# A two-block decoder on one core: the rotary halves by a shuffle, the cross attentions' tail by halves of the heads, and a new table of due times

## The chip, the cores and the metric

The kernel runs on one core of a Trainium2 chip. The metric is the device time of one execution in microseconds (us); smaller is better. TensorE, VectorE (DVE), ScalarE (ACT), GpSimd (POOL) and SyncE (SP, which issues DMAs) each work through a queue of their own in order, and wait for each other on semaphores.

## The reference

Eight sequences of 256 tokens and 256 channels go through two decoder blocks, everything in float32. With `norm` for a layer normalisation without weights:

```
x = norm(x + attention(x))                    # stage a0: one head of 256
x = norm(x + cross_attention(x, ctx, mask))   # stage x0: 16 heads of 16, 77 keys
x = norm(x + mlp(x))                          # stage f: 256 -> 1024 -> 256, piecewise-linear gelu, quantised
x = norm(x + linear_attention(x))             # stage l: 8 heads of 32, exp features, causal
x = norm(x + cross_attention(x, ctx, mask))   # stage x1: 16 heads of 16, 77 keys
x = norm(ffn(x))                              # stage m, and the experts
# ffn: h = layernorm(x), causal convolution of 3 taps over the tokens, q, k, v = h @ attn_w
#   q = q*cos + rotate_half(q)*sin, k the same, with rotate_half(x) = concat([-x2, x1]) in each head of 16
#   x = x + softmax(mask(q k^T / 4)) v @ proj_w
#   x = x + expert(layernorm(x)), one of 4 experts for each token
```

## The kernel before

The first part of the program keeps x of all eight sequences in SBUF, turned (channels on partitions), and takes one sequence ("batch" b below) at a time through a stage. Everything of one batch in flight (PSUM `ps`, the scratch `big`, `qT`, `kz`, `rden`, `R`, ...) exists twice, for even and odd b. The second part, routing and the experts, is the same in both kernels.

Each engine's program is a list of small steps. A step waits on its semaphores, issues some instructions and signals. The order of the steps on every engine comes from one table, `DUE`: for each stage a pace and a due time for each step. A step of batch b is due at its own time plus b times the pace, and `in_order` sorts all steps of an engine by that number. The numbers do nothing else: no time is waited for.

The steps that matter here, with their lines in the profile:

- Cross attentions x0 and x1. q, v: the products for queries and values (L384, L555). d0, d1: VectorE takes the row maxima (L1306; in x1 a mask is added first, L1304) of the scores m0, m1 (L578). mt, mc: negated maxima are turned on TensorE (L595) and copied (L1333). st0, st1: turned scores, 8 heads each, all four banks of PSUM (L611, L616). e0, e1: their exponentials on ScalarE (x0: L997 from PSUM; x1: L1006 from SBUF, after the masks k0, k1 on VectorE, L1341). pv: weighted sums, and by a product with ones the denominators, for 16 heads (L638). rd: 1/denominator as exp(-ln) (L1021, L1022). oT: the division (L1352). y: output product (L384). r, sq, ss, rs, x: residual add (L1273), square (L932), sums (L390), rstd (L943, L945), normalised x (L1283).
- Linear attention l. mp: two products, maps of q and k (L384). ft: four exponential features (L1084 to L1088). s0, s1, ma, mb, lo: masked scores. val: values (L734). sq1, sqs, rm: square (L1105), sums by head (L742), rms (L1110, L1111).
- Last attention m. ss, rs, cv: sums, rstd (L1125, L1126) and the convolution on VectorE (L1456 to L1467). Four products make queries and keys: with the weights (k, q) and with weights whose halves of each head are swapped (kt, qt). GpSimd makes the swapped weights once. VectorE multiplies the straight ones with cos and the swapped ones with sin and adds (L1479 to L1496). p0 to p2: scores for the maxima d0 to d2 (L1323). t0 to t2: turned scores (L840, L847, L851), e0 to e2 their exponentials (L1013). n2, ro: second layer normalisation and router logits (L1522 to L1534), kz: keys masked for even and odd heads (L1139).

PSUM is full: each half of `ps` has four banks. In the cross attentions before, values stand in bank 0 and queries in 3, the 16 heads' sums in bank 0, denominators in 1, y in 2.

## Time and profile before

| | before |
|---|---|
| median of 3 runs | 1288.92 us (1288.84 to 1292.93) |
| profiled execution, its own time | 1283.7 us |
| its span in the profile | 1281.9 us |
| TensorE busy | 1100.2 us, 86% |
| VectorE busy | 645.0 us, 50% |
| ScalarE busy | 464.0 us, 36% |
| mean granted clock of TensorE | 0.927 |

The stages follow one another with some overlap. By the first ScalarE step of each batch, one stage's first and last batch start at: x0 119.5 and 251.4 us, f 273.9 and 418.9, l 445.7 and 548.3, x1 565.7 and 687.7, m 716.8 and 930.3. The shares of the whole span are means over six stages with different limits, so the rows to read are those of one batch in the middle of each.

### The profile page before, as it was taken

To read this page: it belongs to the slowest core of one execution; us is meant where nothing else is said; L and a number is where in the kernel's file an instruction comes from. 1 tells how busy PE (TensorE), PEld (TensorE's weight loads), DVE (VectorE), ACT (ScalarE), POOL (GpSimd) and SP (SyncE) were. 2 spreads that over 40 slices of the span, in tenths; PEclk is the share of its full clock that TensorE was granted. 3 is DMA by queue.
4 is the path that set the end of the run, shared out by engine and by line. 5 is a ranking of instruction groups with operands and counts; after the bars stand their busy time and mean duration, and the time that the engine had idled before them with its cause. 6 is when DMAs were issued, how large, how long until landed. Compare 5 with 4: busy or idle time off the path is not lost. (4 is left out here: it accounts for less than half of the span.)

```text
span 1281.9 us, 20750 instructions
## 1 busy us (share of the span) xinstructions
PE 1100.2 (86%) x8578; PEld 771.7 (60%) x8579; DVE 645.0 (50%) x1047; ACT 464.0 (36%) x701; POOL 119.5 (9%) x218
## 2 busy tenths in 40 slices
PE   7997898978887899987887879999997449999995
PEld 6885565657676667754554556666664326566663
DVE  3444223248988733446777456666665322223221
ACT  2332434457675635443444323333332101111110
POOL 0000000000000000001000000000000012433342
PEclk9998978798998899998998799999998669999998
DMA  9300000000000000000000030000000250101110
GB/s 284 104 1 1 2 1 2 1 1 1 1 1 0 1 1 2 1 9 6 7 4 2 28 137 18 18 18 18 18 18 18 77 186 25 29 29 33 37 37 16
DMA packets 29515, 38.03 MB, mean 30 GB/s; under 512 B 8528, under 2 KB 25916, under 8 KB 28413
## 3 DMA queue, kind: packets, MB, share of 16 engines
q1 hardware_dynamic: 24477, 26.65, 6.3%
q0 software_dynamic: 2736, 7.08, 1.8%
q10 hardware_dynamic: 2224, 3.15, 0.7%
q8 instruction: 62, 1.02, 0.3%
q14 instruction: 16, 0.13, 0.0%
HBM read 30.58 MB, written 6.68 MB: 29 GB/s over the span
## 5 line engine op out<-in xcount | busy, mean ns | idle before, releaser
L1806 PE MATMUL ps<-w_up,hT 128*128 x304 | 135.3, 598 | 0.6 <-ACT hT L1840 0.6
L1806 PEld LDWEIGHTS ps<-w_up,hT 128*128 128x128 f32 x304 | 56.9, 192 | 65.6 <-issue 65.4
L1942 DVE TENSOR_TENSOR hid<-ps,silu 128x1024 f32<-128x1024 f32 x19 | 23.3, 1225 | 123.0 <-ACT silu L1849 123.0
L384 PE MATMUL ps<-big,w_up 128*128 128x256 f32 x320 | 76.8, 385 | 0.8 <-ACT big L908 0.8
L384 PE MATMUL ps<-XT,w_up 128*128 128x256 f32 x256 | 64.3, 401 | 12.3 <-ACT big L1006 10.5
L638 PE MATMUL ps<-big,vexp 77*32 77x256 f32 (+2 forms) x1024 | 58.2, 376 | 18.1 <-ACT big L997 9.3
L1815 PE MATMUL ps<-w_down,hidT 128*128 x304 | 70.4, 385 | 2.9 <-DVE hidT L1936 2.9
L1815 PEld LDWEIGHTS ps<-w_down,hidT 128*128 128x128 f32 x304 | 58.8, 194 | 19.0 <-issue 11.7
L664 PE MATMUL ps<-XT,w_up 128*128 128x256 f32 x256 | 64.3, 408 | 6.0 <-ACT rstd L945 5.4
L384 PE MATMUL ps<-oT,w_up 128*128 128x256 f32 x192 | 60.7, 471 | 8.8 <-DVE oT L1352 8.2
L1352 DVE TENSOR_TENSOR oT<-ps,rden 128x512 f32<-128x512 f32 x24 | 16.6, 692 | 101.0 <-ACT rden L1022 101.0
L384 PEld LDWEIGHTS ps<-big,w_up 128*128 128x128 f32 x320 | 59.0, 190 | 12.6 <-issue 4.4
L1323 DVE TENSOR_REDUCE mx<-ps 128x8 f32<-128x2048 f32 (+1 forms) x24 | 54.9, 2290 | 21.6 <-PE ps L823 20.7
L384 PEld LDWEIGHTS ps<-XT,w_up 128*128 128x128 f32 x256 | 49.0, 198 | 25.5 <-issue 19.2
L1849 ACT ACTIVATE silu<-ps 128x1024 f32<-128x1024 f32 x19 | 19.5, 1024 | 121.9 <-PE ps L1806 121.9
L638 PE MATMUL ps<-big,cf 77*32 77x256 f32 (+2 forms) x1024 | 63.3, 398 | 0.0
L664 PEld LDWEIGHTS ps<-XT,w_up 128*128 128x128 f32 x256 | 52.6, 208 | 17.4 <-issue 6.1
L678 PE MATMUL ps<-big,w_up 128*128 128x256 f32 x256 | 60.2, 389 | 0.8 <-DVE big L1398 0.8
L376 PE MATMUL ps<-w_up,big 128*128 128x256 f32 x192 | 49.9, 406 | 12.7 <-DVE big L1259 6.9
L1021 ACT ACTIVATE rden<-ps 128x512 f32<-128x512 f32 x24 | 14.3, 597 | 128.1 <-PE ps L638 128.1
L1013 ACT ACTIVATE big<-ps 128x2048 f32<-128x2048 f32 x24 | 45.1, 1879 | 41.8 <-PE ps L851 41.3
L384 PEld LDWEIGHTS ps<-oT,w_up 128*128 128x128 f32 x192 | 43.6, 236 | 22.7 <-DVE oT L1352 14.0
(254 smaller groups left out, 2052.7 us busy)
## 6 DMA issues: line engine op xcount, KB each, us to landing
w_up<-in_e_up SPq DMA_DIRECT2D x7, 1024.0 KB, 10.8
XT<-in_x SPq DMA_DIRECT2D x8, 256.0 KB, 5.4
w_up<-in_f_w SPq DMA_DIRECT2D x2, 1024.0 KB, 8.5
residual_rows<-big SPq DMA_DIRECT2D x8, 256.0 KB, 2.1
h_rows<-big SPq DMA_DIRECT2D x8, 256.0 KB, 2.1
w_down<-in_e_down SPq DMA_DIRECT2D x2, 1024.0 KB, 13.3
w_down<-in_e_down ACTq DMA_DIRECT2D x2, 1024.0 KB, 17.3
w_up<-in_e_up ACTq DMA_DIRECT2D x1, 1024.0 KB, 14.9
```

What stands on the lines that cost most here:

```text
L376: last = pe.matmul(dst[:, tt, :], lhs[:, kt, tt * P:tt * P + P], rhs[:, kt, :], start=kt == 0, stop=kt == KT - 1)
L384: last = pe.matmul(dst[:, m, :], weight[:, kt, m * P:m * P + P], rhs[:, kt, :], start=kt == 0, stop=kt == KT - 1)
L638: last = pe.matmul(ps[j][32 * g:32 * g + 32, o + first:o + S], lhs, p, start=i == 0, stop=i == len(todo) - 1)
L664: last = pe.matmul(ps[j][:, S * m:S * m + S], wt["f_w1"][:, kt, P * m:P * m + P], XT[:, b, kt, :], start=kt == 0, stop=kt == KT - 1)
L678: last = pe.matmul(bank(j, e)[:, 0:S], wt["f_w2"][:, m, e * P:e * P + P], hidden[:, m, :], start=m == 0, stop=m == FF0 // P - 1)
L1013: act.activation(part(j, 2048 * i, 2048), ps[j][:, :], ACT.Exp, scale=HD ** -0.5)\
L1323: dve.tensor_reduce(dst, src, AX, ALU.max).then_inc(sem(f"m_max{i}"), 1)
L1352: dve.tensor_tensor(oT[j][:, :], bank(j, 0), rden[j][:, :], ALU.mult).then_inc(sem("att_oT"), 1)
L1806: mm = pe.matmul(ps[0][:, 512 * c:512 * c + 512], hT[:, kt, :], w_up[:, kt, bass.ds(e * (2 * FFE) + 512 * c, 512)], start=kt == 0, stop=kt ...
L1815: mm = pe.matmul(ps[1][:, 1536:1536 + D], hidT[:, P * m:P * m + P], w_down[:, m, bass.ds(e * D, D)], start=m == 0, stop=m == FFE // P - 1)
L1849: act.activation(silu[:, :], ps[0][:, 0:FFE], ACT.Silu).then_inc(sem("silu"), 1)
L1942: dve.tensor_tensor(hid[:, :], ps[0][:, FFE:2 * FFE], silu[:, :], ALU.mult).then_inc(sem("expert_hidden"), 1)
```

## The change

1. Rotary: the kt and qt products and their weights are gone. VectorE multiplies a product with sin (the table has its signs swapped to suit) and with cos, moves the sin part by a shuffle between partitions (swap of the halves of each head of 16) and adds. The query product stands in bank 3 and no longer waits for the values to leave bank 0; the first scores p0 wait for that instead.
2. Cross attentions: in x0 the second exponential is two instructions of 1024 columns. In both, weighted sums with denominators go in two halves of eight heads, each half with banks of its own (0 and 1, 2 and 3). Values move to bank 2 and y to bank 0. Inverse and division go by halves too.
3. All due times and paces are new, those of the stages whose code is unchanged too.

```diff
-    "m": (12.653, {"sq": 369.7, "rs": 371.84, "cv": 372.11, "ss": 372.85, "v": 374.06, "kt": 374.69,
...
+    "m": (55.162, {"experts": 2435.464, "stor": 2435.474, "sq": 2447.437, "rs": 2453.049, "cv": 2461.356,
...
+            def cross_weigh(s, half):
+                def step(b):
+                    j = b % 2
+                    pe.wait_ge(sem(f"att_exp{half}"), nth(ATT[s], b))
+                    if half == 0:
+                        pe.wait_ge(sem("x0_exp1_low" if s == "x0" else "x1_masked1"), b + 1)
                     for den in range(2):
...
+                        for par in range(2):
+                            for g in range(4):
+                                h = 8 * half + 2 * g + par
+                                lhs = onesexp[0:C, par, :] if den else vexp[j][0:C, 0, 32 * h:32 * h + 32]
+                                last = pe.matmul(bank(j, 2 * half + den)[32 * g:32 * g + 32, 0:S], lhs, probs[j][0:C, h, :],
+                                                 start=par == 0, stop=par == 1)
+                    last.then_inc(sem("att_weighed" if half else "x_weighed0"), 1)
...
-            def m_kt(b):
-            def m_qt(b):
...
             def m_q(b):
                 j = b % 2
-                pe.wait_ge(sem("att_v"), nth(ATT["m"], b))
-                turned_product(bank2(j, 0), wt["m_q"], conv[j]).then_inc(sem("q_product"), 1)
+                pe.wait_ge(sem("m_conv"), b + 1)
+                turned_product(bank2(j, 3), wt["m_q"], conv[j]).then_inc(sem("q_product"), 1)
...
                         pe.wait_ge(sem("m_kz"), b + 1)
+                        pe.wait_ge(sem("att_v"), nth(ATT["m"], b))
...
-            def x0_exp(t):
+            def x0_exp(t, low, n):
...
+                    o = 512 * low
+                    act.activation(part(j, 2048 * t + o, 512 * n)[0:C, :], ps[j][0:C, o:o + 512 * n], ACT.Exp,
+                                   bias=col("bk4", b)[0:C, :], scale=HD ** -0.5)\
+                        .then_inc(sem(f"att_exp{t}" if low + n == 4 else "x0_exp1_low"), 1)
...
+            def cross_inverse(s, half):
+                def step(b):
+                    j = b % 2
+                    act.wait_ge(sem("att_weighed" if half else "x_weighed0"), nth(ATT[s], b))
+                    r = half2(rden[j])[:, half, :]
+                    link(act.activation(r, bank(j, 2 * half + 1)[:, 0:S], ACT.Ln))
+                    act.activation(r, r, ACT.Exp, scale=-1.0).then_inc(sem("att_rden" if half else "x_rden0"), 1)
...
+            swap = [i ^ (HD // 2) for i in range(32)]
+
+            def rotary(dst, product, cosine, sine, moved):
+                link(dve.tensor_tensor(sine, product, both(const("sin")), ALU.mult))
+                dve.tensor_tensor(cosine, product, both(const("cos")), ALU.mult)
+                link(dve.stream_shuffle(moved, sine, swap))
+                return dve.tensor_tensor(dst, cosine, moved, ALU.add)
```

TensorE in the middle of the last attention, before: the products for values, swapped keys, (turned maxima of the batch before in `ps1`), swapped queries, first turned scores, straight keys.

```order
L376 MATMUL ps0<-w_up,big0 128x256 x4
L384 MATMUL ps0<-big0,w_up 128x256 x4
L595 MATMUL ps1<-cb,mn1 128x128 x2
L384 MATMUL ps0<-big0,w_up 128x256 x4
L840 MATMUL ps1<-cb 128x512 x4
L847 MATMUL ps1<-qT1,kz1 128x256 x4
L851 MATMUL ps1<-mT1,cb 128x256 x4
L847 MATMUL ps1<-qT1,kz1 128x256 x4
L851 MATMUL ps1<-mT1,cb 128x256 x4
L384 MATMUL ps0<-big0,w_up 128x256 x4
```

The same place now; the first product is the query's, the second the output product y of the batch two before.

```order
L389 MATMUL ps0<-big0,w_up 128x256 x4
L381 MATMUL ps0<-w_up,oT0 128x256 x4
L600 MATMUL ps1<-cb,mn1 128x128 x2
L845 MATMUL ps1<-cb 128x512 x4
L852 MATMUL ps1<-qT1,kz1 128x256 x4
L856 MATMUL ps1<-mT1,cb 128x256 x4
L852 MATMUL ps1<-qT1,kz1 128x256 x4
L856 MATMUL ps1<-mT1,cb 128x256 x4
L389 MATMUL ps0<-big0,w_up 128x256 x4
```

Two products are gone, and no product stands between the turned maxima (L600) and the first turned scores (L845) any more.

ScalarE in the linear attention, before: square of the residual, four features of batch b, square of the values of b-1, then rstd of b-2 and the rms of b-1.

```order
L932 ACTIVATE rden1<-R1 128x512
L1084 ACTIVATE big1<-ps1,cols 128x512
L1085 ACTIVATE big1<-ps1,cols 128x512
L1087 ACTIVATE big1<-ps1,cols 128x512
L1088 ACTIVATE big1<-ps1,cols 128x512
L1105 ACTIVATE big0<-ps0 128x512
L943 ACTIVATE rstd1<-ps1,cf 128x256
L945 ACTIVATE rstd1<-rstd1 128x256
L1110 ACTIVATE rden0<-ps0,cf 128x512
```

And now.

```order
L937 ACTIVATE rden1<-R1 128x512
L948 ACTIVATE rstd1<-ps1,cf 128x256
L950 ACTIVATE rstd1<-rstd1 128x256
L1099 ACTIVATE big1<-ps1,cols 128x512
L1100 ACTIVATE big1<-ps1,cols 128x512
L1102 ACTIVATE big1<-ps1,cols 128x512
L1103 ACTIVATE big1<-ps1,cols 128x512
L1120 ACTIVATE big0<-ps0 128x512
L1125 ACTIVATE rden0<-ps0,cf 128x512
```

The rstd pair moved from behind the square L1105 (now L1120) to ahead of the features. On TensorE its sums, which stood behind val, now stand right behind mp.

ScalarE in the second cross attention, before: inverse of b-2's denominators, query copy, square, mask, values, rstd, then both exponentials in a row.

```order
L1022 ACTIVATE rden0<-rden0 128x512
L975 ACTIVATE qT0<-ps0,cols 128x256 x2
L932 ACTIVATE rden0<-R0 128x512
L1029 ACTIVATE big0<-ps0 77x256
L988 ACTIVATE vexp0<-ps0 77x8x16 x2
L943 ACTIVATE rstd0<-ps0,cf 128x256
L945 ACTIVATE rstd0<-rstd0 128x256
L1006 ACTIVATE big1<-big1 77x2048 x2
L1021 ACTIVATE rden1<-ps1 128x512
```

And now, from the second exponential of one batch to the query copy of the next.

```order
L1014 ACTIVATE big1<-big1 77x2048
L1030 ACTIVATE rden1<-ps1 128x256
L1031 ACTIVATE rden1<-rden1 128x256
L1030 ACTIVATE rden1<-ps1 128x256
L1031 ACTIVATE rden1<-rden1 128x256
L937 ACTIVATE rden1<-R1 128x512
L1014 ACTIVATE big0<-big0 77x2048
L993 ACTIVATE vexp1<-ps1 77x8x16 x2
L948 ACTIVATE rstd1<-ps1,cf 128x256
L950 ACTIVATE rstd1<-rstd1 128x256
L1044 ACTIVATE big1<-ps1 77x256
L980 ACTIVATE qT1<-ps1,cols 128x256 x2
```

The first exponential of a batch (L1014 on `big0`) moved ahead of the next batch's values, rstd, mask and query copy, and the inverses come by halves.

## Rows read from the trace of the kernel before

**Rows 1.** The page, part 1: busy us, share of the span, instructions.

```profile
PE 1100.2 (86%) x8578; PEld 771.7 (60%) x8579; DVE 645.0 (50%) x1047; ACT 464.0 (36%) x701; POOL 119.5 (9%) x218
```

**Rows 2.** Stretches, their length, each engine's busy time, clock, DMA: a0, x0, f, l, x1, m.

```profile
60.50:71.30 10.80, 10.80 (x54) 9.51 (x53) 4.47 (x12) 4.22 (x10) 0.00 (x0) 1.00 0.00 2
197.55:215.47 17.92, 15.34 (x190) 10.82 (x193) 6.07 (x14) 7.55 (x10) 0.78 (x2) 0.90 0.01 2
215.47:235.62 20.15, 18.37 (x190) 12.43 (x193) 5.68 (x11) 7.55 (x10) 2.07 (x8) 0.75 0.00 1
345.27:364.93 19.66, 16.34 (x72) 13.43 (x72) 18.55 (x23) 14.19 (x20) 0.00 (x0) 1.00 0.00 0
386.11:408.62 22.51, 18.93 (x72) 15.54 (x72) 18.73 (x23) 14.30 (x20) 0.00 (x0) 0.85 0.00 0
528.65:542.77 14.12, 13.81 (x136) 10.48 (x135) 5.28 (x9) 6.88 (x13) 0.00 (x0) 1.00 0.00 1
664.49:681.70 17.21, 14.09 (x173) 9.15 (x173) 13.16 (x15) 7.78 (x13) 1.07 (x3) 1.00 0.01 2
846.74:878.78 32.04, 30.52 (x344) 20.82 (x342) 22.38 (x48) 11.14 (x15) 1.27 (x1) 1.00 0.05 18
...
119.49:251.44 131.95, 117.27 (x1243) 80.55 (x1244) 38.08 (x64) 49.89 (x66) 7.01 (x20) 0.82 0.01 1
```

**Rows 3.** Timeline, last attention, TensorE: start, busy, work, [idle before, releaser].

```profile
850.27 1.99 PE L376 MATMUL ps<-w_up,big 128*128 128x256 f32 x8 [0.81 <-DVE big L1467]
...
852.10 1.89 PE L384 MATMUL ps<-big,w_up 128*128 128x256 f32 x8
...
853.94 1.95 PE L384 MATMUL ps<-big,w_up 128*128 128x256 f32 x8
...
855.72 1.03 PE L840 MATMUL ps<-cb 128*128 128x512 bf16 x4
...
868.92 2.81 PE L638 MATMUL ps<-big,vexp 128*32 128x256 f32 x64 [0.61 <-ACT big L1013]
...
874.85 1.14 PE L819 MATMUL ps<-kz,qT 32*128 32x512 f32 x8
```

**Rows 4.** The same stretch, VectorE and ScalarE.

```profile
862.77 0.69 DVE L1484 TENSOR_TENSOR big<-ps,cf 128x512 f32<-128x512 f32 x1
...
864.96 1.33 ACT L1139 ACTIVATE kz<-big,cf 128x512 f32<-128x512 f32 x2 [0.68 <-DVE big L1490]
...
868.35 2.29 DVE L1323 TENSOR_REDUCE mx<-ps 128x8 f32<-128x2048 f32 x1 [2.10 <-PE ps L823]
```

**Rows 5.** Timeline of the first cross attention: exponential, weighted sums, output product, query product.

```profile
195.35 1.96 ACT L997 ACTIVATE big<-ps,cols 77x2048 f32<-77x2048 f32 x1 [0.33 <-PE ps L616]
...
197.46 1.93 PE L638 MATMUL ps<-big,vexp 77*32 77x256 f32 x32 [1.31 <-ACT big L997]
...
203.31 3.64 PE L384 MATMUL ps<-oT,w_up 128*128 128x256 f32 x8 [1.27 <-DVE oT L1352]
...
209.12 1.99 PE L384 MATMUL ps<-XT,w_up 128*128 128x256 f32 x8
```

**Rows 6.** Timeline of the linear attention, ScalarE.

```profile
521.73 0.70 ACT L1088 ACTIVATE big<-ps,cols 128x512 f32<-128x512 f32 x1
...
523.25 0.60 ACT L1105 ACTIVATE big<-ps 128x512 f32<-128x512 f32 x1 [0.83 <-PE ps L734]
```

**Rows 7.** Timeline of the second cross attention, VectorE and ScalarE.

```profile
658.56 2.29 DVE L1341 TENSOR_TENSOR big<-ps,big 77x2048 f32<-77x2048 f32 x1 [1.41 <-PE ps L616]
...
659.62 0.47 ACT L943 ACTIVATE rstd<-ps,cf 128x256 f32<-128x256 f32 x1 [1.21 <-PE ps L390]
...
660.88 3.71 ACT L1006 ACTIVATE big<-big 77x2048 f32<-77x2048 f32 x2 [0.34 <-DVE big L1341]
...
663.13 1.44 DVE L1306 TENSOR_REDUCE mx<-big 128x16 f32<-128x1232 f32 x1
```

More of the change, by code:

```diff
@@ L316, in part_one @@
         squares = [part(j, 0, 512) for j in two]
-        straight, turned, keys, straight_q, turned_q = ([part(j, 512 * i, 512, 2) for j in two] for i in range(5))
+        straight, turned, moved, keys, straight_q, turned_q, moved_q = ([part(j, 512 * i, 512, 2) for j in two]
+                                                                       for i in range(7))
         probs1 = [part(j, 4096, 2048, H) for j in two]
@@ new lines, in step, with m_weigh @@
+                    last.then_inc(sem("att_weighed" if half else "x_weighed0"), 1)
+                return step
+            def m_weigh(b):
+                j = b % 2
+                pe.wait_ge(sem("att_exp0"), nth(ATT["m"], b))
+                pe.wait_ge(sem("att_exp1"), nth(ATT["m"], b))
+                pe.wait_ge(sem("att_exp2"), b + 1)
+                for den in range(2):
+                    for half in range(2):
+                        todo = [(par, kb) for kb in range(2) for par in range(2)]
+                        for i, (par, kb) in enumerate(todo):
+                            for g in range(4):
+                                h = 8 * half + 2 * g + par
+                                lhs = onesexp[:, par, :] if den else vexp[j][:, kb, 32 * h:32 * h + 32]
+                                p = probs1[j][:, 4 * g + 2 * half + par, :] if kb else probs[j][:, h, :]
+                                o = 512 * den + S * half
+                                last = pe.matmul(ps[j][32 * g:32 * g + 32, o + P * kb:o + S], lhs, p,
+                                                 start=i == 0, stop=i == len(todo) - 1)
+                last.then_inc(sem("att_weighed"), 1)
@@ L1488, in m_rope_k @@
                 dve.wait_ge(sem("m_k_product"), b + 1)
-                link(dve.tensor_tensor(straight[j], bank2(j, 2), both(const("cos")), ALU.mult))
-                dve.tensor_tensor(keys[j], straight[j], turned[j], ALU.add).then_inc(sem("m_keys"), 1)
+                if b >= 2:
+                    dve.wait_ge(sem("att_weighed"), nth(ATT["m"], b - 2))
+                rotary(keys[j], bank2(j, 2), straight[j], turned[j], moved[j]).then_inc(sem("m_keys"), 1)
             def m_rope_q(b):
@@ L1494, in m_rope_q @@
                 dve.wait_ge(sem("q_product"), nth(Q["m"], b))
[L1495 to L1496 removed]
+                if b >= 2:
+                    dve.wait_ge(sem("att_weighed"), nth(ATT["m"], b - 2))
+                rotary(qT[j][:, :, :], bank2(j, 3), straight_q[j], turned_q[j], moved_q[j]).then_inc(sem("m_q"), 1)
             def m_sum(b):
```

131 lines of the change are left out of this document (44 added, 87 removed), and 56 rows, old and new, of the table DUE.

## The prediction

> **What bounds the kernel now.** I read the page first, then the busy time by stretches, then one batch of each stage as a timeline, with the waits in it. TensorE is busy for 1100.2 of 1281.9 us [rows 1], but the stages have different limits, and [rows 2] has one batch of each. The first attention has TensorE busy for all of its 10.80 us. The first cross attention takes 17.92 to 20.15 us a batch: TensorE 15.3 to 18.4, VectorE under 6.1. Its granted clock is 0.90 in the one and 0.75 in the other. The feed-forward stage takes 19.66 us at clock 1.00 and 22.51 at 0.85; VectorE is busy 18.6 in either, so VectorE sets it, and what TensorE loses to the clock arrives late. The linear attention is TensorE's (13.81 of 14.12). The second cross attention takes 17.21 with no engine full (14.09 and 13.16): a chain through four engines. The last attention is TensorE's (30.52 of 32.04, clock 1.00). What follows it, routing and experts, is unchanged.
>
> Every sequence of steps comes from DUE, and nearly all of DUE is replaced. So the change has to be priced as five new cycles, each by the trace's own durations. In each I walked one batch through the new order until the start of the next one came out at the same distance, and checked the method on the old orders.
>
> **Last attention.** Removed: the two turned products of a batch. They are the rows at 852.10 and 853.94, and the starts around them are 1.8 us apart [rows 3]. The queue has nothing else in that place, so 32.04 - 3.6 = 28.4. Then the waits. The 0.81 us in front of the values product goes [rows 3]: conv is now covered by the weighted sums, 5.3 us from 868.92 on. Added: the old query product stood between the turned maximum and the first turned scores; nothing does now, so VectorE's copy is waited for, 0.4. The maxima d0 now stand behind both rotaries and the normalisation n2, whose ScalarE step stands behind the masked keys (1.33 [rows 4]) and the values copy (about 0.7). From the second exponential's end that is 1.3 + 0.7 + 0.5 + 2.2 and the reduction's 2.3 [rows 4], 7.0 us. TensorE has 5.8 of work to put beside it, so about 1.2 of wait. With 0.3 of small ones: 28.4 - 0.8 + 0.4 + 1.2 + 0.3 = 29.5, so 2.5 saved in each of seven intervals. The first batch saves its two products too, 3.6. Together 21.
>
> VectorE loses nothing: four products by a table stay four (0.69 each [rows 4]), and two shuffles come on top. No row shows a shuffle. The near bound is the 128x512 product, 0.69; the far one the reduction over 2048, 2.29. I take 0.7, as it reads and writes the same 512 columns. The second rotary then ends some 1.5 us before anything waits for it, so up to 1.4 a shuffle costs nothing; at 2.29 it costs 2 x (2.29 - 1.4) = 1.8 a batch, 14 us in all. GpSimd's turning of the weights goes; it had no one waiting in steady state, so 0.
>
> The Trainium skill, "VectorE: DVE Perf Modes", section "The perf-mode tier table (the rule you actually need)", has the shuffle at the 1x rate, about 2400 ns for 2048 elements. An estimate from that page would be 0.6 to 0.7 us here, which leaves the 21 as it is.
>
> **First cross attention.** With the second exponential halved, the first weighted sums start after about 1.05 us instead of 1.96, and the last division follows a quarter of the sums' tail. In [rows 5] TensorE waits 1.31 before the sums and 1.27 before the output product. In the new order I get 0.2 and 0.5. ScalarE pays some 0.7 more a batch and is busy 7.6 of 20, so nothing. The output product of [rows 5] took 3.64 at the low level where the same shape takes 1.99 at the high one. So a batch at full clock was 17.92 - 1.65 = 16.3, and the new one is 14.6: 7 x 1.7 = 12. The seven intervals took 131.95 us at clock 0.82 [rows 2], against 7 x 16.3 = 114: the low clock costs 18. Each low stretch here begins soon after the two waits over 1.2 us. With them gone TensorE idles 1.0 in 14.6, like the last attention, which keeps 1.00. I take back two thirds, 12. Together 24.
>
> **Feed-forward.** Same instructions. The new order puts the second index and fraction ahead of the sum, so VectorE waits at most 0.6 at full clock: 19.5 against 19.66. The old order's single wait of TensorE for the sum, 3 us, becomes 1.7, so I expect shorter low stretches: 5 of the 8 us or so that four batches lost. At worst 0.
>
> **Linear attention.** The normaliser's step on ScalarE moves ahead of the four feature exponentials, and its sums stand behind the map products. In the old order the square L1105 came after a 0.83 wait, with the features long done [rows 6]. In the new one, counted from the start of the map products: sums start at 3.5, rstd at 4.7, its two instructions 0.9, the features 2.4, the square 0.6, so the products of squares start at 8.8. TensorE is there at 7.8. One us of wait replaces 0.25 of the old one, with 0.1 saved elsewhere: 14.1 becomes 14.95. Six intervals: 5 lost.
>
> **Second cross attention.** Here the new order is worse by my count. On ScalarE the first exponential e0 (half of the 3.71 pair [rows 7]) now stands ahead of values, rstd, mask and query copy, and all of these gate the next batch's scores. The loop: mask-add and maximum 2 x 1.44 [rows 7], scores 1.1, the same again 2.9, negated maxima 0.6, turn, copy and first turned scores 2.1, mask-add 2.29 [rows 7], residual add 0.9, square 0.6, exponential 1.9, values 0.4, rstd 0.9 (0.47 its first half [rows 7]), mask 0.4, query 0.8, scores and handoffs 1.1. That is 19.0 against 17.21 [rows 2]. What the halves save, a division earlier, lies inside the loop's slack. Seven intervals: 13 lost. Queued behind the late scores are both weighted sums and VectorE's next maxima. Ends: 0 if the loop closes elsewhere, and 13 more if the clock falls too.
>
> **The sum.** -21 - 24 - 5 + 5 + 13 = -32; the first attention keeps its order on TensorE, 0. The profiled execution took 1283.7 us (span 1281.9), the median of the runs is 1288.92, 5.2 above it. 1283.7 - 32 = 1251.7, and on the median's scale 1257.
>
> **Rivals.**
> - *The work goes, the clock stays (0.25).* The low stretches of the first cross attention follow its rhythm, not its waits: -12 instead of -24, feed-forward 0. -21 - 12 + 5 + 13 = -15: 1274. For it: the second cross attention has waits of 1.2 to 1.3 too and 1.00 [rows 2], so such a wait alone doesn't lower it.
> - *The two losses don't appear (0.13).* The loops I found in linear and second cross attention have slack that I miss: -32 - 14 = 1243. Against it: the method gave the old periods within 0.3.
> - *Slower (0.07).* TensorE falls to the low level where it idles most. The second cross attention would idle 5 of 19 us; the first one lost 3.9 a batch to it (20.15 against 16.3). At that price 7 x 3.9 = 27 more, with the first stage keeping its clock loss: -15 + 27 = +12: 1301. It turns slower once that stage loses over 15, 2.1 a batch. Behind this stands the Trainium skill, "TensorE: Matmul & The Clock Gate", section "What's actually happening": activity is what releases the throttle, so a stage that idles more should fall. The trace agrees in the first cross attention and not in the second, so it keeps the small chance.
> - *Nothing measurable (0.07).* The losses are twice mine and the clock gives nothing: within 0.3%, 1285 to 1293. 0.3% is about what a measurement of this kernel tells from no change.
>
> **How the numbers follow.** The forecast itself, with most of the clock back, has 0.48: 1257, own range 1248 to 1267. The range takes in the second rival's 1243 and the first one's 1274 with the slow shuffle's part: 1240 to 1283, leaving out the tails of about 0.1 on either side. Faster 0.48 + 0.25 + 0.13 = 0.86, same 0.07, slower 0.07.
>
> **What would show it.** Distance of one batch to the next in the changed profile: last attention 29.5 (right) or 32 (a wait took the products' place; above 31 the shuffle is dear). First cross attention: 14.6 and clock above 0.95, or 17 to 19 at 0.75. Linear: 14.95, with the square L1120 behind the features. Second cross attention: 19.0, the scores waiting for the query copy. Shuffle row: 0.7. The prediction is wrong if the stages' starts drift apart at the seams between stages, which I took as unchanged, or if the second cross attention loses its clock.

## The result: 1233.9 us, 55 us less than before

The changed kernel takes 1233.93 us (median of 4 runs, 1231.25 to 1241.63), the kernel before 1288.91; the ratio is 0.9576, 95% interval 0.9529 to 0.9623. The forecast was 1257 with a range of 1240 to 1283: right in its sign, too small, and the time lies outside the range. The profiled execution took 1235.1 us.

The page of the changed kernel, part 1, beside [rows 1]: TensorE is busy 41 us less.

```profile
PE 1059.0 (86%) x8450; PEld 731.2 (59%) x8451; DVE 656.9 (53%) x1095; ACT 467.5 (38%) x741; POOL 114.0 (9%) x210
```

One batch of x0, f, l, x1 (two of them) and m, columns as in [rows 2]:

```profile
166.01:180.83 14.82, 13.60 (x194) 9.55 (x190) 5.83 (x10) 7.89 (x15) 0.78 (x2) 1.00 0.00 1
336.98:356.55 19.57, 16.34 (x72) 13.42 (x72) 18.64 (x22) 14.20 (x20) 0.00 (x0) 1.00 0.00 1
456.30:471.07 14.77, 14.04 (x142) 10.32 (x138) 5.15 (x7) 6.83 (x14) 0.00 (x0) 1.00 0.01 1
591.44:611.31 19.87, 15.63 (x172) 10.30 (x172) 13.28 (x15) 8.03 (x14) 1.07 (x3) 0.91 0.03 6
611.31:632.39 21.08, 18.56 (x172) 11.28 (x172) 13.38 (x15) 8.03 (x15) 1.07 (x3) 0.76 0.02 5
801.92:830.86 28.94, 27.15 (x326) 17.35 (x326) 23.68 (x52) 11.02 (x17) 1.27 (x1) 1.00 0.06 20
```

Four batch distances came out within 0.6 us of the forecast: 14.82 (14.6), 19.57 (19.5), 14.77 (14.95), 28.94 (29.5). The second cross attention was forecast at 19.0 at full clock and takes 19.9 and 21.1 at 0.91 and 0.76.

The distances are not the whole program, though. To see where the time went, both traces were cut at VectorE's residual adds: a stage's stretch runs from the first batch's add to the last one's, and the seam behind it from there to the next stage's first add. Before, for x0, f to l, l, l to x1, x1 and m:

```profile
149.09:281.94 132.85, 117.11 (x1256) 79.69 (x1255) 39.11 (x65) 57.40 (x75) 7.97 (x24) 0.82 0.01 1
...
451.78:476.39 24.61, 21.62 (x194) 15.94 (x192) 8.43 (x12) 9.54 (x15) 0.00 (x0) 1.00 0.01 1
476.39:567.69 91.30, 87.90 (x876) 65.90 (x877) 34.34 (x45) 45.50 (x80) 1.22 (x4) 1.00 0.01 3
567.69:603.11 35.42, 24.60 (x247) 15.73 (x246) 22.31 (x22) 9.34 (x17) 3.87 (x4) 0.86 0.03 6
603.11:733.40 130.29, 105.70 (x1137) 66.74 (x1136) 87.02 (x92) 54.27 (x82) 5.37 (x15) 0.90 0.02 4
...
790.28:1010.08 219.80, 200.01 (x2280) 133.34 (x2278) 138.63 (x296) 73.28 (x95) 8.89 (x7) 0.96 0.05 18
```

The same stretches of the changed kernel:

```profile
146.24:252.68 106.44, 97.70 (x1271) 68.64 (x1269) 40.14 (x73) 60.18 (x99) 5.60 (x16) 1.00 0.01 2
...
415.32:435.08 19.76, 17.98 (x178) 13.13 (x177) 8.46 (x12) 9.64 (x15) 0.00 (x0) 1.00 0.01 2
435.08:536.96 101.88, 94.53 (x912) 69.01 (x912) 36.99 (x48) 45.83 (x83) 1.40 (x4) 1.00 0.02 4
536.96:566.44 29.48, 21.20 (x216) 13.09 (x217) 18.47 (x20) 8.25 (x14) 1.07 (x3) 0.83 0.02 4
566.44:706.30 139.86, 115.48 (x1145) 72.81 (x1144) 88.45 (x99) 56.18 (x96) 5.34 (x15) 0.84 0.02 3
...
759.90:961.02 201.12, 180.29 (x2192) 113.84 (x2192) 146.35 (x319) 72.52 (x95) 8.88 (x7) 0.97 0.06 20
```

With the stretches not shown, in us (seams are the stretches between stages):

| stretch | before | after | change | forecast |
|---|---|---|---|---|
| start to x0's first add | 149.09 | 146.24 | -2.9 | 0 |
| x0 | 132.85 | 106.44 | -26.4 | -24 |
| seam x0 to f | 26.58 | 25.19 | -1.4 | 0 |
| f | 143.26 | 137.45 | -5.8 | -5 |
| seam f to l, l, seam l to x1 | 151.33 | 151.12 | -0.2 | +5 |
| x1 | 130.29 | 139.86 | +9.6 | +13 |
| seam x1 to m | 56.88 | 53.60 | -3.3 | -3.6 |
| m | 219.80 | 201.12 | -18.7 | -17.5 |
| rest | 271.8 | 272.3 | +0.5 | 0 |

Together -48.6 against -32. The other 6.4 us of the 55 are not in these two traces: the execution profiled before was 5.2 us faster than its median, the one after 1.2 us slower.

Of the 23 us between the forecast of 1257 and the measured 1233.9, 6.4 are that step, 5.2 the linear attention with its seams, 4.3 the start to x0's first add and the seam x0 to f, 3.4 x1, 2.4 x0 and about 1.3 the rest.

The single steps that the forecast named, of the changed kernel. TensorE's waits in the first cross attention, 1.31 and 1.27 in [rows 5], are now 0.59 and 0.64:

```profile
197.95 1.07 PE L639 MATMUL ps<-big,vexp 77*32 77x256 f32 x16 [0.59 <-ACT big L1004]
...
203.17 1.96 PE L389 MATMUL ps<-oT,w_up 128*128 128x256 f32 x8 [0.64 <-DVE oT L1369]
```

The shuffle takes 0.72, as taken:

```profile
852.47 0.72 DVE L1504 STREAM_SHUFFLE big<-big 128x512 f32<-128x512 f32 x1
```

In the second cross attention TensorE waits 0.93, 1.17 and 1.76 in a batch (0.38 more for the turned maxima's copy), and then the output product takes 3.62 instead of 1.99: it runs at the low clock level.

```profile
592.33 0.81 PE L583 MATMUL ps<-kz,qT 32*128 32x154 f32 x16 [0.93 <-ACT qT L980]
...
596.17 0.81 PE L583 MATMUL ps<-kz,qT 32*128 32x154 f32 x16 [1.17 <-DVE mx L1323]
...
600.60 0.29 PE L600 MATMUL ps<-cb,mn 128*128 128x128 bf16 x2 [1.76 <-DVE mn L1308]
...
602.53 3.62 PE L389 MATMUL ps<-oT,w_up 128*128 128x256 f32 x8
```

### The profile page after: what moved, and what is told of

Its sections match the earlier page's. It is cut to its first block and busy times, and to the rows that moved or that the text cites. A ratio compares the mean times of both kernels' runs of the same rounds, so it can differ in the third digit from the quotient of the medians.

```text
span 1233.3 us, 20588 instructions
## 1 busy us (share of the span) xinstructions
PE 1059.0 (86%) x8450; PEld 731.2 (59%) x8451; DVE 656.9 (53%) x1095; ACT 467.5 (38%) x741; POOL 114.0 (9%) x210
## 5 line engine op out<-in xcount | busy, mean ns | idle before, releaser
L1021 ACT ACTIVATE big<-ps 128x2048 f32<-128x2048 f32 x24 | 45.1, 1878 | 93.5 <-PE ps L856 93.5
L937 ACT ACTIVATE rden<-R 128x512 f32<-128x512 f32 x40 | 25.1, 627 | 124.3 <-DVE R L1290 103.0
L1862 ACT ACTIVATE silu<-ps 128x1024 f32<-128x1024 f32 x19 | 19.4, 1023 | 122.7 <-PE ps L1819 122.7
L684 PE MATMUL ps<-XT,w_up 128*128 128x256 f32 x256 | 60.7, 392 | 4.0 <-ACT rstd L950 4.0
L698 PE MATMUL ps<-big,w_up 128*128 128x256 f32 x256 | 59.2, 385 | 5.2 <-DVE big L1422 5.2
L389 PE MATMUL ps<-oT,w_up 128*128 128x256 f32 x192 | 56.4, 445 | 6.5 <-DVE oT L1369 4.5
L389 PE MATMUL ps<-XT,w_up 128*128 128x256 f32 x256 | 60.1, 383 | 1.1 <-ACT rstd L950 1.1
L395 PE MATMUL ps<-rden,cf 128*128 128x256 f32 x160 | 46.3, 414 | 13.7 <-ACT rden L937 13.6
L684 PEld LDWEIGHTS ps<-XT,w_up 128*128 128x128 f32 x256 | 50.3, 197 | 12.2 <-issue 5.1
L698 PEld LDWEIGHTS ps<-big,w_up 128*128 128x128 f32 x256 | 48.5, 192 | 14.7 <-DVE big L1422 8.0
L389 PEld LDWEIGHTS ps<-oT,w_up 128*128 128x128 f32 x192 | 41.1, 225 | 20.4 <-issue 9.6
L389 PEld LDWEIGHTS ps<-XT,w_up 128*128 128x128 f32 x256 | 47.9, 190 | 8.7 <-issue 1.8
L1358 DVE TENSOR_TENSOR big<-ps,big 77x2048 f32<-77x2048 f32 x16 | 36.6, 2287 | 24.7 <-PE ps L621 24.7
L389 PE MATMUL ps<-big,w_up 128*128 128x256 f32 x192 | 48.8, 400 | 0.8 <-ACT big L913 0.8
L1323 DVE TENSOR_REDUCE mx<-ps 128x16 f32<-128x1232 f32 x16 | 23.0, 1437 | 47.9 <-PE ps L588 47.9
L381 PE MATMUL ps<-w_up,big 128*128 128x256 f32 x192 | 47.2, 391 | 0.0
## 6 DMA issues: line engine op xcount, KB each, us to landing
w_down<-in_e_down ACTq DMA_DIRECT2D x2, 1024.0 KB, 16.8
w_up<-in_e_up ACTq DMA_DIRECT2D x1, 1024.0 KB, 14.3
```

The lines of the kernel that those rows point to most:

```text
L381: last = pe.matmul(dst[:, tt, :], lhs[:, kt, tt * P:tt * P + P], rhs[:, kt, :], start=kt == 0, stop=kt == KT - 1)
L389: last = pe.matmul(dst[:, m, :], weight[:, kt, m * P:m * P + P], rhs[:, kt, :], start=kt == 0, stop=kt == KT - 1)
L395: last = pe.matmul(dst, lhs, rhs[:, kt, :], start=kt == 0, stop=kt == KT - 1)
L684: last = pe.matmul(ps[j][:, S * m:S * m + S], wt["f_w1"][:, kt, P * m:P * m + P], XT[:, b, kt, :], start=kt == 0, stop=kt == KT - 1)
L698: last = pe.matmul(bank(j, e)[:, 0:S], wt["f_w2"][:, m, e * P:e * P + P], hidden[:, m, :], start=m == 0, stop=m == FF0 // P - 1)
L937: act.activation(rden[j][:, :], R[j][:, :], ACT.Square).then_inc(sem("ln_squared"), 1)
```

## Experiments

Three questions: what the removed products are worth, what holds or drops TensorE's clock in the cross attentions, and what an order of steps costs between stages. "Clock" is the granted TensorE clock of a stretch.

### The removed products alone (e1), and with the last attention's order (e5)

e1 is the kernel before with only point 1 of the change in its code; the old due times stay (those of the removed steps kt, qt, tk, tq and turned have no use). e5 is e1 with the changed kernel's sequence of m, scaled to the old pace:

```diff
-    "m": (12.653, {"sq": 369.7, ... "vc": 375.61, "k": 375.86, "rk": 377.32, "q": 380.25, "d0": 381.58, ...
+    "m": (12.653, {... "q", "rk", "rq", "k", "v", "d0" in the order of the changed kernel
```

> The kernel before, its orders untouched, with only the rotary's halves swapped by shuffles: the two turned products of a batch and their weights are gone, the query product fills its own bank, no attention goes by halves. Theory A (the last attention's gain is the two removed products): its batch falls from 32.04 by 3.6, with some of it lost to waits of the old order, to 28.5 to 29.5, eight batches save 20 to 25 us and the kernel takes 1264 to 1269; all other stages keep their lengths. Rival B (the gain of the last attention needs its new order): the batch stays above 31 and the kernel above 1280. The shuffle's own row should show 0.6 to 0.8 us.

> The shuffle-only kernel with the last attention in the changed kernel's order (queries, keys, values and both rotaries ahead of the maxima); all other stages keep the orders of before, nothing goes by halves. In the shuffle-only kernel TensorE waited 2.09 us for the rotated queries and the batches alternated between 31.7 and 33.3. Theory A (the removed products only pay once the queries' product is early): the batch falls to 29.0, the stretch from the last attention's first to its last residual add from 226 to about 201, and the kernel to 0.98 of before, 1258 to 1268. Rival B (something of the halves or of the neighbouring stages is needed as well): above 31 a batch, 1280 or more.

Measured: e1 1292.62 us, ratio 1.0057 (1.0026 to 1.0088): slightly slower than before. e5 1274.17 us, ratio 0.9889 (0.9808 to 0.9970). In e1, the last attention's stretch from first to last add, and its scores waiting for the rotated queries:

```profile
798.05:1024.04 225.99, 191.34 (x2192) 116.38 (x2192) 146.92 (x320) 72.59 (x95) 8.87 (x7) 0.92 0.05 18
```

```profile
877.99 1.14 PE L805 MATMUL ps<-kz,qT 32*128 32x512 f32 x8 [2.09 <-DVE qT L1466]
```

The same stretch of e5:

```profile
798.70:998.94 200.24, 179.37 (x2192) 113.40 (x2192) 146.34 (x319) 72.55 (x95) 8.88 (x7) 0.97 0.06 20
```

Without the two products a batch went from 32.0 to 31.7 and 33.3 in turn: the query product still stood late, behind the turned maxima, so rotary by shuffle came later still, and the wait cost clock (0.92). With the query product early the batch is 28.93. So rival B holds for e1, theory A for e5's stage. (Not all of e1's loss is the last attention's: its stretch is 6.2 longer, but that execution's x0 and f, unchanged in code and order, are 3.5 and 3.4 longer too.) e5's kernel is slower than A expected, as the seam x1 to m grew from 53.4 to 64.8: the new sequence doesn't fit the old one of x1.

### Order without the halves (e2), a whole exponential (e3), a whole second cross attention (e13)

e2: the code of before with the due times of the changed kernel in all stages but m. e3, of the changed kernel:

```diff
-                                   e1a=x0_exp(1, 0, 2), e1=x0_exp(1, 2, 2), rd0=...
+                                   e1=x0_exp(1, 0, 4), rd0=...          # due where e1a was
```

In e3 the first sums wait for this whole exponential, where they waited for its first half. e13 moves pv0, rd0 and oT0 of x1 right ahead of pv, rd and oT, and the first sums wait for att_exp1 too, the first inverse for att_weighed.

> The kernel before, its code untouched (turned products, no halves), with the changed kernel's orders in every stage but the last attention, which keeps its old one. Theory A (the pipeline between stages is shorter by the order alone, and the first cross attention's clock follows the rhythm): 36 us of the measured 55 lie outside the last attention, some 12 of them are the halves' work, so about 24 are won here: 1265. The seam stretches (last residual add of one stage to the first of the next) should be shorter by 1.4, 4.9, 5.9 and 3.3 us, as in the changed kernel. Rival B (the clock comes back only where the halves take the waits of 1.3 us away): the first cross attention stays at 17.9 to 20 us a batch at clock 0.8, and the kernel takes 1279 or more.

> The changed kernel with the second exponential of the first cross attention in one piece again (sums, inverses and divisions still by halves). Theory A (waits of 1.2 to 1.3 us of TensorE start the low clock there): the wait ahead of the weighted sums grows by 0.9, the batch from 14.82 to 15.7 at full clock and to 18 or more on the mean since the clock falls below 0.9: 1252 to 1260. Rival B (the rhythm of the old order did it): the clock stays at 1.00, the batch is 15.2 to 15.7, the kernel 1237 to 1240.

> The changed kernel with the second cross attention's weighted sums, inverses and divisions whole again: both sums stand together behind the second scores and wait for both exponentials, both inverses wait for both sums, both divisions stand behind the negated maxima; the first cross attention keeps its halves. Theory A (the prediction's: the halves' gain lies in slack there): batch 19.9 to 20.5, the kernel within 4 us of 1234. Rival B (TensorE loses the cover of its wait for the first maximum, idles longer in one piece and stays at the low level): batch 21 to 24, the kernel 1243 to 1262.

Measured: e2 1331.97 us (ratio 1.0377, 1.0327 to 1.0427), e3 1267.00 (0.9821, 0.9746 to 0.9896), e13 1267.84 (0.9855, 0.9820 to 0.9890). The cross attentions, first to last add. e2, x0 and x1:

```profile
150.61:281.20 130.59, 115.34 (x1272) 79.41 (x1270) 39.30 (x66) 56.80 (x78) 7.95 (x24) 0.85 0.01 1
599.96:762.66 162.70, 130.67 (x1132) 76.46 (x1130) 84.97 (x84) 52.19 (x79) 5.37 (x15) 0.71 0.01 3
```

e3, x0:

```profile
151.20:282.06 130.86, 120.23 (x1271) 82.30 (x1269) 40.59 (x72) 59.11 (x92) 5.60 (x16) 0.82 0.01 1
```

e13, x1:

```profile
575.52:740.38 164.86, 133.59 (x1145) 78.64 (x1144) 89.45 (x100) 55.37 (x96) 5.34 (x15) 0.71 0.01 3
```

The order alone brings x0 little time (130.6 against 132.9) and little clock (0.85 against 0.82). It does bring what the first attention, feed-forward and the linear attention show: e2 has 78.86, 138.40 and 101.92 for their stretches, the changed kernel 78.86, 137.45 and 101.88, the kernel before 83.40, 143.26 and 91.30. Making one exponential whole, 0.85 us a batch at full clock (e10 below has 15.67 against 14.82), costs x0 24 us: the wait ahead of the sums goes from 0.59 to 1.44, and the output product takes 3.0 to 3.8 us in six of eight batches. In x1 the halves are worth 25 us, though the forecast called them slack: without them TensorE has nothing to put beside the first maximum and waits 3.03 us in one piece, and a batch takes 23.9. The new order without the halves doesn't pay in either cross attention; the halves in the old order weren't tried. In e2 the seams x0 to f and f to l were 25.19 and 19.75, as in the changed kernel, but that of l to x1 was 33.50.

### Useless work against the low clock (e9, e10)

Both kernels compute scores of the first cross attention a second time over the first, before they signal; what is computed stays the same. e9: the kernel before, both scores of x0. e10: e3, the first scores only.

```diff
+                    for again in range(2 if s == "x0" else 1):      # e10: and tt == 0
                     for t in range(KT):
                         for g in range(4):
...
                     last.then_inc(sem(f"att_scores{tt}"), 1)
```

> The kernel before, with both maxima's score products of the first cross attention done twice into the same place (the second time over the first, the signal after the second): 0.9 us of useless work each, ahead of TensorE's waits of 1.31 and 1.27 us, 16 times over eight batches. Theory A (the idle waits start the low clock, so work put into them returns it): the stage's clock rises from 0.82 to above 0.95, its batch falls from 17.9 to 20 to 16.3, the kernel is 10 to 20 us faster than before. Rival B (the clock follows the stage's rhythm or its heat): clock unchanged or lower, and up to 14 us of useless work on top: 0 to 14 us slower.

> The kernel of the whole second exponential (1267.0, first cross attention at clock 0.82) with only the first maxima's score products done twice, 0.9 us of useless work ahead of its wait of 1.44 us. Theory A: the clock of that stage returns to 1.00, the batch is 15.6 to 15.8 instead of 18.5 to 19.9, the kernel takes 1239 to 1244. Rival B: clock 0.82 stays, 1265 to 1272.

Measured: e9 1270.68 us, ratio 0.9894 (0.9861 to 0.9927); e10 1242.15 (0.9653, 0.9606 to 0.9699) against e3's 1267.00. e9, x0 from first to last add, and its sums:

```profile
149.10:265.15 116.05, 106.23 (x1544) 76.05 (x1543) 39.11 (x65) 57.40 (x75) 7.50 (x24) 0.99 0.01 2
```

```profile
206.31 1.93 PE L639 MATMUL ps<-big,vexp 77*32 77x256 f32 x32 [0.56 <-ACT big L998]
```

e10, the same two:

```profile
148.15:259.73 111.58, 102.19 (x1415) 72.86 (x1413) 40.11 (x73) 59.17 (x92) 5.60 (x16) 1.00 0.01 2
```

```profile
203.28 1.07 PE L616 MATMUL ps<-big,vexp 77*32 77x256 f32 x16 [0.69 <-ACT big L981]
```

With 288 more instructions in that stretch (1544 against 1256) TensorE is busy 10.9 us less, and the stage is 16.8 us shorter. e3 to e10: 19.3 us. (Of e9's 16.8 the kernel shows 14.2, in part as f is 3.3 longer in the profiled execution, 146.56 at 0.90.) Nothing is signalled earlier for it; only the idle time is filled. So it is TensorE's waiting that brings the low level there. Page "TensorE: Matmul & The Clock Gate" of the Trainium skill, section "A second HAM failure mode: psum-queue depth-cycling", describes a kernel in which TensorE idles briefly but often between groups of products and the clock goes back and forth; the trace agrees (0.82 to 0.99 once the waits are filled).

Waits of this size don't always do it. In the second cross attention of the kernel before, in a batch of 17.21 us at clock 1.00, TensorE waits as long, twice in a row:

```profile
678.00 0.81 PE L578 MATMUL ps<-kz,qT 32*128 32x154 f32 x16 [1.22 <-ACT rstd L945]
680.14 1.97 PE L384 MATMUL ps<-XT,w_up 128*128 128x256 f32 x8 [1.34 <-ACT big L1006]
```

What tells the two stages apart no run shows.

### The second cross attention (e4, e6, e7, e11, e14, e15, e17)

All are the changed kernel with an edit in x1. e4 moves e0 on ScalarE behind the query copy (due 2255.891 to 2266.0). e7: the second scores wait for the mask addition, not for the reduction behind it. e6 and e11: useless products, three and six of 128x256 (e6), two and three (e11). e14: e7's edit with two and four. e15 is e11 again and e17 is e14 again, in another session.

```diff
+            def filler(n, late):
+                def step(b):
+                    j = b % 2
+                    if late:
+                        pe.wait_ge(sem("x1_added"), 2 * b + 2)
+                    for i in range(n):
+                        pe.matmul(bank(j, 0)[:, S:2 * S] if late else bank(j, 0)[:, 0:S], wt["x1_q"][:, 0, 0:P],
+                                  wt["x1_q"][:, 1, :], start=True, stop=True)
...
                     else:
-                        pe.wait_ge(sem("att_max0"), nth(ATT[s], b))
+                        pe.wait_ge(sem("x1_added"), 2 * b + 1)          # e7, e14: in x1
```

> The changed kernel with one step of the second cross attention moved on ScalarE: its first exponential e0 stands behind the next batch's values, normalisation, mask and query copy again, as before the change, instead of ahead of them. Theory A (that place is what makes its batch longer, and the idling what lowers its clock): the batch falls from 19.9 by 1.8 to about 18, and the clock from 0.84 back above 0.9, together 13 to 20 us: 1214 to 1221. Rival B (the loop closes elsewhere, through VectorE's masked scores): 19.9 stays, 1232 to 1236.

> The changed kernel with useless products added to TensorE's queue in the second cross attention, where it waits: three 128x256 products between the query product and the first maxima's scores (a wait of 0.93 us) and six between the second weighted sums and the turned maxima (a wait of 1.76 us), into a bank nobody reads at that time. They add about 2.2 us of work a batch and nothing that a later step needs. Theory A (TensorE's idling is what lowers the clock there): the clock of the stage rises from 0.84 to above 0.95, the batch falls from 19.9 and 21.1 to 18.2 to 19.2, the kernel takes 1221 to 1229 although it does more work. Rival B (the clock follows something else, or the products only cost): clock 0.84 or lower, batch 20 to 22, 1234 to 1245.

> The changed kernel with one wait of the second cross attention made shorter: the second maxima's scores wait for VectorE's mask addition (which has read the scores from PSUM) and no longer for the reduction behind it, 1.44 us. Theory A (a batch is one loop through VectorE's two mask additions and reductions): VectorE's idle 0.60 us ahead of the second addition goes, 19.9 becomes 19.3, and TensorE's wait of 1.17 goes too, so the clock rises: 5 to 12 us, 1222 to 1229. Rival B: the weighted sums stand between the two scores on TensorE and only the 1.17 moves elsewhere: 1231 to 1235.

> The changed kernel with fewer useless products in the second cross attention: two of 128x256 ahead of the first maxima's scores and three ahead of the turned maxima, sized to the waits of 0.93 and 1.76 us (three and six ran 0.5 and 1.1 us over them). Theory A (the waits need only be short, the rest of the filling is cost): batch 18.0 to 18.6 at clock above 0.95, the kernel 1218 to 1224. Rival B (less work gives less clock): clock 0.84 to 0.92, batch 19.4 to 21, the kernel 1228 to 1235.

> The changed kernel with useless products in the second cross attention (two ahead of the first maxima's scores, four ahead of the turned maxima) and its second scores waiting only for the mask addition. With the clock held, theory A (the loop runs through VectorE's additions and reductions): 18.23 a batch becomes 17.6, seven intervals, 4 us: 1216 to 1219. Rival B (the loop closes over TensorE and the normalisation): 18.2, 1221.

> The kernel with two and three useless products once more, as the one to compare with on the same chip: 1220 to 1226, clock 0.957.

> The best kernel once more, for comparison on the same chip: 1208 to 1214, second cross attention 17.55 a batch at clock 1.00.

| | us | ratio to before, same session | x1 batch | x1 clock |
|---|---|---|---|---|
| changed kernel | 1233.93 | 0.9576 (0.9529 to 0.9623) | 19.9, 21.1 | 0.84 |
| e4 | 1235.80 | 0.9616 (0.9574 to 0.9657) | 20.2 | 0.87 |
| e7 | 1234.29 | 0.9565 (0.9488 to 0.9643) | 20.4 | 0.85 |
| e6 | 1227.40 | 0.9524 (0.9452 to 0.9597) | 19.4, 22.7 | 0.95 |
| e11 | 1221.65 | 0.9521 (0.9483 to 0.9558) | 18.24 | 0.96 |
| e15 | 1223.96 | 0.9521 (0.9488 to 0.9555) | 18.24, one 21.1 | 0.92 |
| e14 | 1210.93 | 0.9422 (0.9393 to 0.9451) | 17.55 | 1.00 |
| e17 | 1211.31 | 0.9410 (0.9381 to 0.9439) | 17.55 | 1.00 |

e4: rival B. Moving the exponential, which the forecast had in the loop, gains nothing. In its trace the 1.17 is gone, but 0.99 stands ahead of the first sums and the wait for the turned maxima has grown, and the output product is slow as before:

```profile
623.98 0.29 PE L573 MATMUL ps<-cb,mn 128*128 128x128 bf16 x2 [2.10 <-DVE mn L1281]
...
625.90 3.68 PE L362 MATMUL ps<-oT,w_up 128*128 128x256 f32 x8
```

e4 ran at the low level for part of each batch, which can hide what an edit is worth, so e11's trace is the better witness (below).

e7 did neither of what was expected: VectorE's idle time went, but TensorE's three waits became two, one of them 2.31 us, and the clock stayed low. A batch takes 20.4, where the changed kernel's 19.9 and 21.1 are 20.3 on the mean; the stretch is 2.9 shorter (136.93), by its last interval alone (14.3 against 18.2). e6 has theory A's time with products that ran over the waits: 19.39 a batch at 1.00, and 22.7 at 0.85 for two of the seven. e11, sized to the waits, shows the loop at full clock, 18.24 (its first six intervals are at 1.00). The row of e11's useless products ahead of the turned maxima, and the stretch of x1:

```profile
614.91 1.56 PE L573 MATMUL ps<-w_up 128*128 128x256 f32 x6
```

```profile
566.28:693.77 127.49, 113.58 (x1203) 74.51 (x1202) 88.34 (x100) 56.24 (x96) 5.34 (x15) 0.96 0.02 4
```

e11's trace also shows what closes the loop:

```profile
605.65 1.89 PE L362 MATMUL ps<-XT,w_up 128*128 128x256 f32 x8
...
607.12 0.36 ACT L1027 ACTIVATE big<-ps 77x256 f32<-77x256 f32 x1
607.58 0.84 ACT L963 ACTIVATE qT<-ps,cols 128x256 f32<-128x256 f32 x2
```

The query copy (L963) starts 0.04 us after the query product has ended (607.54) and 0.10 after ScalarE is free (607.48). So the forecast's chain through the first exponential is there, but TensorE's own queue, from the first turned scores to the query product, ends as late; the exponential's place alone can't be worth more than a few hundredths.

With the clock held, e7's edit is worth 0.7 a batch after all (theory A): neither VectorE's idle 0.60 nor TensorE's 1.17 is left in e14's trace. (It has one late useless product more than e11.) The stage keeps 1.00:

```profile
561.58:681.12 119.54, 111.43 (x1215) 74.60 (x1214) 87.68 (x100) 56.09 (x96) 5.34 (x15) 1.00 0.02 4
```

That is 20 us less than in the changed kernel for the stage alone, and e14 came out below its expectation as the seam before it (29.48 at 0.83 in the changed kernel, 28.93 at 0.88 in e11) is now 24.98 at 1.00, and x1's last interval, 18.1 in e11, is 14.3. It beats both kernels: 74 us against the kernel before in one session and 76 in the other, and 23 us against the changed kernel's median; their ratios to the kernel before, 0.942 or 0.941 and 0.958, have 95% intervals that don't meet.

### What the linear attention's order costs (e8, e12, e16)

Each moves l's rs on ScalarE behind the next batch's features and square (due 1957.341 to 1966.0): e8 in the changed kernel, e12 in e11, e16 in e14.

> The changed kernel with one step of the linear attention moved on ScalarE: the normalisation rs of a batch stands behind the next batch's features and square again, as before the change. Theory A (the place of rs is what made its batch 14.77 instead of 14.12): the batch falls to 14.1 to 14.3, six intervals, 3 to 4 us, and since each batch then ends later the stretch to the second cross attention grows by 1 to 3: the kernel 1231 to 1234. Rival B (the loop closes elsewhere): batch 14.7, the kernel unchanged or 1 to 3 us slower.

> The same kernel with the linear attention's normalisation step late on ScalarE as well, which alone brought its batch from 14.77 to 14.06 but let the clock fall to 0.72 in the stretch after it (29.5 us became 36.5). Theory A (with the waits of the second cross attention filled that stretch keeps its clock): 4 us of the linear attention stay won, the stretch takes 29 to 32, the kernel is 1 to 4 us faster than with the filling alone. Rival B (that stretch idles by itself, at its clock 0.72): 2 to 4 us slower than with the filling alone.

> The best kernel (early second scores and useless products, 1210.9) with the linear attention's normalisation step late on ScalarE: its batch goes from 14.77 to 14.06, six intervals 4.3 us. Theory A (what a batch gains it pays back by ending later): the stretch to the second cross attention grows from 25.0 to 28 or more at clock 1.00, and the kernel is within 2 us of the best one. Rival B (only the clock took it back): that stretch stays at 25 to 26 at clock 1.00, the kernel is 3 to 4 us faster, 1207.

Measured: e8 1241.08 us (ratio 0.9627, 0.9552 to 0.9703), e12 1228.31 (0.9567, 0.9510 to 0.9624), e16 1219.09 (0.9456, 0.9428 to 0.9485): none is faster than its parent. The batch fell to 14.06 in all three. Stage and seam to x1, e17 (without the edit):

```profile
435.36:537.24 101.88, 96.13 (x932) 70.34 (x932) 36.98 (x48) 45.84 (x83) 1.40 (x4) 1.00 0.02 4
537.24:562.22 24.98, 20.91 (x222) 13.99 (x223) 18.19 (x19) 8.26 (x14) 1.07 (x3) 1.00 0.02 4
```

and e16 (with it):

```profile
439.58:537.18 97.60, 94.78 (x932) 71.39 (x932) 36.98 (x48) 47.05 (x83) 1.40 (x4) 1.00 0.02 4
537.18:569.00 31.82, 23.83 (x222) 15.90 (x223) 18.20 (x19) 8.26 (x14) 1.07 (x3) 0.89 0.02 4
```

The stage gains 4.3, the seam loses 6.8. The seam has the same 222 matmuls, so its 2.9 us more of busy time are the clock's; the other 3.9 are idle time. Where it comes from: in e17 the last batch's rstd (L934) comes ahead of x1's first exponential (L1000),

```profile
542.63 0.47 ACT L934 ACTIVATE rstd<-ps,cf 128x256 f32<-128x256 f32 x1 [4.04 <-PE ps L368]
```

in e16 behind it, 6.8 us later, and TensorE waits for it:

```profile
547.59 1.91 ACT L1000 ACTIVATE big<-big 77x2048 f32<-77x2048 f32 x1 [9.06 <-DVE big L1347]
549.41 0.45 ACT L934 ACTIVATE rstd<-ps,cf 128x256 f32<-128x256 f32 x1
...
550.36 0.71 PE L530 MATMUL ps<-cf,big 128*77 128x128 f32 x2 [5.13 <-ACT rstd L936]
```

The new due time with seven paces on top is 1966.0 + 7 x 41.589 = 2257.1, behind the exponential's 2255.9; the old one was 2248.5. e8 and e12 have the same order and waits of 5.14 and 5.13. So the batches as such needn't end later, as theory A had it: one number moved the last batch's step across the seam. Whether the 4.3 would stay won with that one step left in front wasn't tried. The condition of theory A (clock 1.00 in the seam) wasn't met either. e12 says the same with wide runs (1221 to 1234). Of the rest of e16's loss, x1's stretch is 3.8 longer in the profiled execution (123.35 at 0.96), and the first add came after 32.2 us, in e17 after 27.3.

## Why the prediction was wrong

**Right.** Last attention: 28.94 against 29.5, shuffle 0.72 against 0.7, stretch and seam together -22 against -21. One of its waits is another than forecast: none of 1.2 for the maxima, but 0.52 for an exponential (L1021) and 0.78 for the copy of the turned x (L1148); that they add up to about the same is luck. Feed-forward -5.8 against -5. Linear attention's distance 14.77 against 14.95: the named step does set it, as moving it back gives 14.06 (e8), but its wait is 0.45 and not 1.0. (The forecast's own terms, 14.1 + 1.0 - 0.25 - 0.1, come to 14.75 and not 14.95; those of the second cross attention to 18.9 and not 19.0.) First cross attention: waits 0.6 where 0.2 and 0.5 stood, 14.82 against 14.6. Its full-clock batch of before, worked out as 16.3, is 16.37 in e9, and the clock's price, worked out as 18 us, is 16.8.

**The step that failed first: "the seams between stages 0".** Each stage's term was its batch distance times its intervals. But an order also fixes how long a batch stays under way: the new order of l has the output product one batch behind the maps, not two, and the normalised x follows the residual add after 13.8 us, not 24.0. So its stretch grows by 10.6 (0.65 in each of five intervals, and the last two are 14.77 and 13.26 where they were 10.68 and 10.02), and its two seams shrink by 10.8 (24.61 to 19.76, 35.42 to 29.48): 151.33 before, 151.12 after, where +5 stood. The start to x0's first add and the seam x0 to f gave 4.3 more (-2.9 and -1.4). e2 shows the first seam, 19.75, and the stretch, 101.92, with the old code: the order does it. In the seam to x1 the clock has a part as well (24.98 at 1.00 in e14, 33.50 at 0.69 in e2).

**The first rival and two thirds of the clock.** I took back 12 of 18 us in the first cross attention out of doubt. The cause named was right, and e3, e9 and e10 show it: all of it comes back, as both waits fall below 0.7 (0.6 each, where 0.2 and 0.5 stood). The term missed by 2.4 and not by 6, as the batch is 0.2 longer than forecast and the last interval takes 17.5.

**The term of the second cross attention, +13.** Size +9.6, near it by luck. At full clock the loop is 18.24, not 19.0, and TensorE's queue closes it together with the chain through the first exponential (e11), so moving that step gains nothing (e4). What makes 19.9 to 21.1 of it is the low level after waits of 0.93, 1.17 and 1.76: with the first and the last of these filled the stretch takes 127.49 (e11), 2.8 less than before, where its last two intervals, 22.47 and 20.22, ran at the low level as well. So the +9.6 is the clock's, which I had put only into the range's upper end. That the halves lie in slack there failed too: 25 us without them (e13). A loop too long and a clock loss left out offset one another in the sum.

**The step to the median's scale, +5.2.** The median before was taken to lie 5.2 above the profiled execution for good, and the same was added after. In six sessions the median before was 1284.2 to 1288.9, and single runs of one clock (0.927) lie near 1284 or near 1289. The profiled executions reach the first residual add after 27 or after 31 to 33 us: before in 27.3, after in 27.2, e1 in 31.9, e8 in 31.8, with the same instructions up to there. The first loads aren't the reason, as the first matmuls start at 5.3 us before and 5.1 in e1. But a product of before,

```profile
14.29 1.97 PE L384 MATMUL ps<-big,w_up 128*128 128x256 f32 x8 [0.78 <-ACT big L908]
```

takes in e1

```profile
15.28 3.75 PE L385 MATMUL ps<-big,w_up 128*128 128x256 f32 x8 [0.78 <-ACT big L894]
```

and the next one 3.77 instead of 1.99. That is what such products take at the low level (3.64 in [rows 5]), although the granted clock is read as 1.00 in both stretches. So executions with the same instructions up to there differ by some 5 us; that this is the step of 5.2 is likely, not shown, as the other runs have no trace. With 1.2 on the other side it makes 6.4 of the miss.

**Rivals.** "The work goes, the clock stays" is refuted by x0 at 1.00. "The two losses don't appear" is half true, for another reason: of +18, +9.4 appeared. (It took back 14 for 1243 where the sum holds 18; 18 would have given 1239, below the range's lower end.) "Slower" by TensorE's clock in the second cross attention did begin (0.90 to 0.84), at some 2 us a batch (20.3 against 18.24).

## What to carry to other kernels

Price an order by the whole stretch from one stage's first output to the next stage's first, not by the distance of batches times their number: here a longer cycle gave all of it back at the seams (10.6 and 10.8). When one due time moves, look at where the last batch's step lands among the next stage's first ones: it cost 6.8 where the stage had gained 4.3 (e16). Where TensorE waits about a us several times a batch and the products behind it take twice their time, look at the clock before the loop: shorten or fill the waits first, since until then the effect of any other edit is hidden (e7 was worth nothing in a batch without filling and 0.7 with it). Work removed from the busiest engine is worth nothing until the step behind it is ready earlier (e1).

## What was not expected of the hardware

Useless products make a kernel faster: the kernel before by 1.1% (e9), the changed one by 0.6 to 1% (e11 and e15; by the ratios their intervals still touch) and, with an earlier signal, by 1.6 to 1.9% (e14, e17), though TensorE executes more instructions (8546 in e14 against 8450). Too many of them cost their overhang: in e6, with 0.5 and 1.1 us over the waits, a batch at full clock takes 19.39 instead of 18.24, and the stage 137.1 us, where e11 and e15 take 127.5 and 131.9. And 0.85 us more of waiting in a batch can cost 3.5 (24 us over seven intervals, e3), with runs of that one kernel from 1252 to 1268.5. And the same first products take 1.97 us in one execution and 3.75 in another, which makes the start of the program some 5 us longer (13 of the 19 profiled executions reach the first add after about 27 us, the other six after 31 to 33).
